# Moving the spread of a quantization scale from TensorE and ScalarE to DMA, in a fused attention and 4-bit feed-forward kernel

## What was changed

- The scales of 13 units (4, 6, 8 and 10 to 19) are no longer spread by TensorE. s_late holds, for each unit, its row (2 pieces of 1024 interleaved values, 4 KB) on the eight partitions i, i+16, ...; one DMA from SBUF to SBUF copies each of them to 16 partitions of s_bc (128 rows of 4 KB, 512 KB a unit). SyncE issues it behind the load of the next unit and behind the weigh of unit v-4.
- Units 0 to 3, 5, 7 and 9 are still spread by TensorE: 14 spreads instead of 40, from all 128 partitions at once. Eight of them stand ahead of unit 0; those of 5, 7 and 9 stand inside units 2, 4 and 6. None stands behind unit 6.
- s_bc is held with nibbles interleaved by the layout of the scales, so ScalarE copies contiguously.
- ScalarE's loop takes the shift of unit u+3 first, then the turned h, SiLU and hidden, and the hold last. The transposes of h use three banks in rotation.
- The scales load ahead of the context (they stood ahead of its fifth part); their powers are computed earlier, and three bursts of 12 idle matmuls stand between the attention products.
- The words of a unit are contiguous in HBM and load in one DMA (before: two).

The diff is cut to the order of the work, the sends, the spreads and the holds; left out are the layouts on the host, the masks and the split of the scales (two strided operations a tile instead of one a block).

```diff
+LANE = 16
+LANES = P // LANE
+ROW = NIBS * BANK
+EARLY = 4
+QUARTER = ROW // 4
+EARLY_LANES = [(0, 2), (1, 3), (4, 6, 8, 10), (5, 7, 9, 11)]
+S_TILES = 2
...
-FIRST_SPREADS = 2
-HOSTED = {0: [2], 1: [3], 2: [4, 5]} | {u: [u + 3] for u in range(3, NU - 3)}
-AFTER_PART = {(0, 0): [(0, 1), (1, 1)], (0, 1): [(2, 0)], (0, 2): [(2, 1)], (2, 0): [(4, 0)], (2, 1): [(4, 1)],
-              (2, 2): [(5, 0), (5, 1)]}
-AFTER_PART |= {(u, p): [(HOSTED[u][0], p)] for u in HOSTED if u not in (0, 2) for p in range(PIECES)}
-LATE_SPREAD = 15
...
+SPREADS = [(0, 0, 6, 1), (1, 0, 7, 1), (0, 1, 2, 1), (1, 1, 3, 1), (2, 0, 6, 2), (2, 1, 2, 2), (3, 0, 6, 2), (3, 1, 2, 2),
+           (5, 0, 6, 2), (5, 1, 4, 2), (7, 0, 6, 2), (7, 1, 4, 2), (9, 0, 6, 2), (9, 1, 4, 2)]
+SPREAD_NO = {(v, piece): e for e, (v, piece, _, _) in enumerate(SPREADS)}
+SPREAD_UNITS = sorted({v for v, *_ in SPREADS})
+SENT_UNITS = [v for v in range(NU) if v not in SPREAD_UNITS]
+EARLY_SPREADS = 8
+HOSTED = {v - 3: v for v in SPREAD_UNITS if v >= EARLY}
...
+WARM_BETWEEN = 12
...
+def spread_after(e):
+    _, _, b0, n = SPREADS[e]
+    return max([i + 1 for i, (_, _, c0, m) in enumerate(SPREADS[:e]) if c0 < b0 + n and b0 < c0 + m], default=0)
...
-            return 3 if i < ONE_BANK_TURNS else 4 + i % 2
+            return 3 + i % TURN_BANKS
...
-            def load_half(u, half):
-                if u >= RAW_SLOTS and half == 0:
+            def load(u):
+                if u >= RAW_SLOTS:
                     sp.wait_ge(nib_ok, u - RAW_SLOTS + 1)
-                n = flat(u) // 2
-                sp.dma_start(raw[:, u % RAW_SLOTS, n * half:n * half + n],
-                             packed[:, UNIT_AT[u] + n * half:UNIT_AT[u] + n * half + n]).then_inc(raw_in[u % RAW_SLOTS], 16)
+                words = packed[P * UNIT_AT[u]:P * (UNIT_AT[u] + flat(u))].rearrange("(p n) -> p n", p=P)
+                sp.dma_start(raw[:, u % RAW_SLOTS, 0:flat(u)], words).then_inc(raw_in[u % RAW_SLOTS], 16)
+            def send_scales(v):
+                if v == SENT_UNITS[0]:
+                    sp.wait_ge(s_lo_ok[LATE_S], NIBS)
+                sp.wait_ge(weighed, weighed_to(v - S_SLOTS, 1))
+                i = v - EARLY
+                rows = s_late[i:P:LANE, :, :].rearrange("k i n -> k (i n)").rearrange("k (o n) -> k o n", o=1)
+                sp.dma_start(s_bc[:, v % S_SLOTS, :, :], rows.to_broadcast([LANES, LANE, PIECES * ROW])).then_inc(
+                    sent_in[v % S_SLOTS], 16)
...
+            sp.dma_start(s_raw[EARLY_S], scales[:, ROW:ROW + QUARTER]).then_inc(scales_in[EARLY_S], 16)
+            sp.dma_start(s_raw[LATE_S], scales[:, 0:ROW]).then_inc(scales_in[LATE_S], 16)
             ctx_rows = ctx_in.rearrange("(k p) n -> p k n", p=P)
             for i, (t, c0, c1) in enumerate(CTX_PARTS):
                 if i == 1:
                     sp.dma_start(ident[:, :], ident_in).then_inc(ident_in_s, 16)
-                if i == 4:
-                    sp.dma_start(s_raw[:, 0:2, :], scales[:, 0:2, :]).then_inc(scales_in[0], 16)
-                    sp.dma_start(s_raw[0:P // 2, 2, :], scales[0:P // 2, 2, :]).then_inc(scales_in[1], 16)
                 sp.dma_start(ctx_land[:, t, c0:c1], ctx_rows[:, t, c0:c1]).then_inc(ctx_in_s[i], 16)
             for u in range(NU):
-                for half in range(2):
-                    load_half(u, half)
+                load(u)
                 if u == RAW_SLOTS:
                     sp.dma_start(ident16[:, :], ident16_in).then_inc(ident16_in_s, 16)
+                if u - 1 in SENT_UNITS:
+                    send_scales(u - 1)
+            if NU - 1 in SENT_UNITS:
+                send_scales(NU - 1)
...
-                n = UNITS[v][1]
-                b0, b1 = spread_banks(v, piece)
-                act.wait_ge(spread_ok, spread_no(v, piece) + 1)
+                n = NIBS * UNITS[v][1]
+                e = SPREAD_NO[v, piece]
+                _, _, b0, banks = SPREADS[e]
+                act.wait_ge(spread_ok, e + 1)
                 if v >= S_SLOTS:
                     act.wait_ge(weighed, weighed_to(v - S_SLOTS, piece))
-                dst = s_bc[:, v % S_SLOTS, piece, 0:n, :]
-                dst = (dst if piece else dst.bitcast(BF16)).rearrange("p n j -> p j n")
-                nc.scalar.copy(dst, ps[:, b0:b1 + 1, 0:n]).then_inc(held_ok, 1)
+                dst = s_bc[:, v % S_SLOTS, piece, 0:n]
+                src = ps[:, b0:b0 + banks, :].rearrange("p b n -> p (b n)")[:, 0:n]
+                nc.scalar.copy(dst if piece else dst.bitcast(BF16), src).then_inc(held_ok, 1)
...
-            for i in range(3, len(CTX_PARTS)):
+            scale_ctx(3)
+            scale_ctx(4)
+            act.wait_ge(scales_in[EARLY_S], 16)
+            act.wait_ge(fac_ok, 1)
+            scales_hi(EARLY_S)
+            scale_ctx(5)
+            hold_scales(0, 0)
+            hold_scales(1, 0)
+            for i in range(6, len(CTX_PARTS)):
                 scale_ctx(i)
-            act.wait_ge(scales_in[0], 16)
-            act.wait_ge(scales_in[1], 16)
-            act.wait_ge(fac_ok, 1)
-            scales_hi(0)
             shift(0)
-            hold_scales(0, 0)
-            scales_hi(1)
-            hold_scales(1, 0)
-            scales_hi(2)
-            shift(1)
+            hold_scales(0, 1)
+            hold_scales(1, 1)
+            act.wait_ge(scales_in[LATE_S], 16)
+            scales_hi(LATE_S)
+            hold_scales(2, 0)
             act.wait_ge(about_ok, 1)
             for j in range(2):
                 nc.scalar.activation(xn.rearrange("p (t j c) -> p t j c", t=KC, j=KC)[:, half],
                                      x2[:, 0:D].rearrange("p (j t c) -> p t j c", j=KC, t=KC)[:, half], ACT.Identity,
                                      scale=l(ABOUT), bias=l(CENTRE)).then_inc(xn_ok, 1)
+            shift(1)
             for j in range(2):
                 act.wait_ge(x_turned, j + 1)
                 nc.scalar.copy(xT[:, 0, 4 * j:4 * j + 4, :].rearrange("p k t -> p (k t)"), ps[:, 4 + j, :]).then_inc(xT_hi, 1)
-            for v in range(FIRST_SPREADS):
-                hold_scales(v, 1)
+            hold_scales(2, 1)
+            shift(2)
             std(1)
             nc.scalar.activation(l(UNREAD), ones16[:, 0:1], ACT.Silu).then_inc(warm_ok, 1)
-            shift(2)
+            hold_scales(3, 0)
+            hold_scales(3, 1)
             act.wait_ge(rstd_ok, 1)
             act.wait_ge(outer_ok, 2)
             link(nc.scalar.activation(l(TMP), l(RSTD), ACT.Copy, scale=l(VAR)))
             nc.scalar.activation(l(SHR), l(RSTD), ACT.Copy, scale=k(SH)).then_inc(inner_ok, 1)
             turned = 0
             for u in range(NU):
-                for v in HOSTED.get(u, []):
-                    for piece in range(PIECES):
-                        hold_scales(v, piece)
-                    if v >= NIB_SLOTS:
-                        shift(v)
-                if u == 2:
-                    act.wait_ge(rbias_ok, 1)
-                    act.wait_ge(xn_ok, 2)
-                    nc.scalar.activation(x2[:, 0:D], x2[:, 0:D], ACT.Identity, bias=c(RBIAS)).then_inc(x_plus, 1)
+                if u + NIB_SLOTS < NU:
+                    shift(u + NIB_SLOTS)
                 for r in TURNS.get(u - 1, []):
                     hold_turned(turned)
                     turned += 1
                     silu(u // 2)
                 if u % 2 == 1 and 3 <= u < UP_UNITS + 3:
                     hidden_hi((u - 3) // 2)
+                if u in HOSTED:
+                    for piece in range(PIECES):
+                        hold_scales(HOSTED[u], piece)
+                if u == 5:
+                    act.wait_ge(rbias_ok, 1)
+                    act.wait_ge(xn_ok, 2)
+                    nc.scalar.activation(x2[:, 0:D], x2[:, 0:D], ACT.Identity, bias=c(RBIAS)).then_inc(x_plus, 1)
         @block.vector
         def _(dve):
...
+                    if u in SPREAD_UNITS:
+                        dve.wait_ge(held_ok, SPREAD_NO[u, piece] + 1)
+                    else:
+                        dve.wait_ge(sent_in[u % S_SLOTS], 16 * sent_to(u))
...
+            greatest()
+            dve.wait_ge(x_scaled, 1)
+            nc.vector.tensor_scalar(xn, xn.bitcast(I32), 255.0, Z1, ALU.min, ALU.subtract).then_inc(x_rounded, 1)
             clip_ctx(0)
-            dve.wait_ge(x_scaled, 1)
-            nc.vector.tensor_scalar(xn, xn.bitcast(I32), 255.0, Z1, ALU.min, ALU.subtract).then_inc(x_rounded, 1)
             clip_ctx(1)
+            powers_greatest()
+            powers_floor()
             turned_lo(0)
-            clip_ctx(2)
-            turned_lo(1)
-            clip_ctx(3)
-            greatest()
-            clip_ctx(4)
-            powers_greatest()
-            clip_ctx(5)
-            powers_floor()
             powers_bits()
             powers_inverse()
             powers_scaled()
-            clip_ctx(6)
+            turned_lo(1)
+            clip_ctx(2)
             hold_powers()
             step(factors(0))
```

(162 more changed lines are left out.)

72 lines of the change are left out of this document (31 added, 41 removed).

## The computation

```python
def fake_quant(x, scale, zp):
    q = jnp.clip(jnp.round(x / scale + zp), 0, 255)
    return (q - zp) * scale
def dequant_q40(w, s, out_features, in_features):      # GROUP = 64
    msb = w >> 4
    lsb = (w & 15 ^ 8) - 8
    g = jnp.concatenate([msb, lsb], axis=1).reshape(-1, GROUP)
    return (g.astype(s.dtype) * s[:, None]).reshape(out_features, in_features)
# x (2, 512, 1024), ctx (2, 1024, 1024), hidden 2752
x = x + matmul(fake_quant(layernorm(x)), fake_quant(ctx))
y = layernorm(x)
a = y @ dequant(w1, s1).T
b = y @ dequant(w3, s3).T
x = x + (silu(a) * b) @ dequant(w2, s2).T
```

## Baseline

| what | value |
|---|---|
| time, median of 3 runs | 170.41 us (170.21 to 171.88) |
| profiled execution, its own time | 172.57 us |
| its span, slowest core (range of cores) | 170.7 us (164.6 to 170.7) |
| TensorE matmul busy | 137.6 us (81%), 726 instructions |
| VectorE busy | 103.5 us (61%) |
| ScalarE busy | 113.2 us (66%), of it s_bc copies 48.8 us (40) |
| DMA queue of the loads | 23.06 MB, 42.6% of 16 engines' span |

### Its profile

How to read it: one execution, slowest core, us unless ns; L and a number is a source line. 1 busy time by engine, 2 the same in 40 slices (tenths; PEclk the granted TensorE clock), 3 DMA queues, 4 the chain that set the end, 5 groups by cost and what they waited for, 6 DMA issues and landing times. The chain is left out here.

```text
span 170.7 us, 1998 instructions; the slowest of 8 cores (164.6 to 170.7 us)
## 1 busy us (share of the span) xinstructions
PE 137.6 (81%) x726; PEld 59.5 (35%) x726; DVE 103.5 (61%) x117; ACT 113.2 (66%) x117; POOL 5.1 (3%) x24
## 2 busy tenths in 40 slices
PE   0929399582999999999999949499529969897792
PEld 0923146341533333333334323233105424332240
DVE  0839556874884938989949829910695206805222
ACT  3483757899949999787777776638606276636810
POOL 1520020000000000000000000000000000000000
PEclk9999957998589999999999999879985899999999
DMA  5999999954242776455634740200400100000011
GB/s 192 234 280 305 299 355 303 307 185 138 111 132 116 245 245 226 158 164 195 244 88 163 246 120 2 61 0 0 123 0 22 43 0 0 0 0 0 4 61 61
DMA packets 8152, 23.18 MB, mean 136 GB/s; under 512 B 1040, under 2 KB 2448, under 8 KB 8144
## 3 DMA queue, kind: packets, MB, share of 16 engines
q1 hardware_dynamic: 8144, 23.06, 42.6%
HBM read 22.53 MB, written 0.52 MB: 135 GB/s over the span
## 5 line engine op out<-in xcount | busy, mean ns | idle before, releaser
L623 DVE TENSOR_TENSOR wdq<-nibs,s_bc 128x4096 f16<-128x4096 int16 (+3 forms) x48 | 74.5, 1597 | 18.8 <-ACT nibs L395 11.1
L408 ACT CAST s_bc<-ps 128x1024 bf16<-128x1024 f32 (+3 forms) x40 | 48.8, 1242 | 38.0 <-PE ps L788 37.9
L824 PE MATMUL ps<-wdq,xT 128*128 128x512 f16 (+1 forms) x288 | 67.2, 381 | 0.4 <-ACT xT L467 0.3
L824 PEld LDWEIGHTS ps<-wdq,xT 128*128 128x128 f16 x288 | 26.4, 101 | 34.2 <-issue 8.3
L824 PE MATMUL ps<-wdq,hT 128*128 128x512 f16 x132 | 34.4, 405 | 0.0
L395 ACT ACTIVATE nibs<-raw 128x2048 int32<-128x2048 int32 (+3 forms) x20 | 31.8, 1590 | 0.0
L788 PE MATMUL ps<-s_parts,picks 32*128 32x512 bf16 (+3 forms) x80 | 15.2, 389 | 9.1 <-ACT s_bc L408 4.0
L649 DVE TENSOR_TENSOR late<-late 128x512 f16<-128x512 f32 (+2 forms) x7 | 3.9, 568 | 28.4 <-ACT late L422 28.4
L824 PEld LDWEIGHTS ps<-wdq,hT 128*128 128x128 f16 x132 | 12.1, 100 | 16.8 <-issue 4.4
L854 PE MATMUL ps<-ident,late 128*128 128x128 f16 x66 | 6.7, 255 | 8.6 <-ACT hT L430 8.6
L741 PE MATMUL ps<-hT,aT 128*128 128x512 f16 x32 | 10.1, 472 | 4.4 <-DVE hT L539 2.6
(11 more groups left out here) (78 smaller groups left out, 46.8 us busy)
## 6 DMA issues: line engine op xcount, KB each, us to landing
raw<-in_packed SPq DMA_DIRECT2D x28, 512.0 KB, 5.3
wdq<-in_ctx SPq DMA_DIRECT2D x7, 512.0 KB, 9.8
raw<-in_packed SPq DMA_DIRECT2D x4, 256.0 KB, 3.4
raw<-in_packed SPq DMA_DIRECT2D x4, 192.0 KB, 14.0
x<-in_x SPq DMA_DIRECT2D x1, 514.0 KB, 3.4
late<-in_scales SPq DMA_DIRECT2D x1, 512.0 KB, 11.6
wdq<-in_ctx SPq DMA_DIRECT2D x2, 256.0 KB, 14.7
raw<-in_packed SPq DMA_DIRECT2D x4, 128.0 KB, 2.1
```

The costliest lines, as they stand in the source:

```text
L408: nc.scalar.copy(dst, ps[:, b0:b1 + 1, 0:n]).then_inc(held_ok, 1)
L623: nc.vector.tensor_tensor(dst, src, by.to_broadcast([P, k1 - k0, NIBS * n]), ALU.mult).then_inc(weighed, 1)
L824: ins = nc.tensor.matmul(ps[:, acc_bank(u), 0:n], turned[:, row, tile + kk, :], w, start=begin, stop=end)
```

## Expected

The prediction took TensorE to bound the up units, and its waits on ScalarE to cost idle time in the down units. Its sum was 170.4 - 4.4 - 12.4 = 153.6, forecast as 154 us, range 148 to 163.

## On the chip

Faster: a run takes 15.5% less time than it did.

| | before | changed |
|---|---|---|
| median | 171.14 us (4 runs) | 146.92 us (144.58 to 147.50, 4 runs) |
| ratio | | 0.845, 95% interval 0.836 to 0.854 |
| profiled execution, its own time | 172.57 us | 144.58 us |
| its span, slowest core | 170.7 us | 142.8 us |

The medians take in executions in which the cores of one die ran at a lower clock and longer, while every ratio, with its interval, is formed without these; the changed kernel's 0.845 rests on 144.58 and 144.59 us.

The account below looks back on a forecast made before the run.

Parts of the forecast that it names:

- the term of the down units: Down units: 8 of TensorE's 11.4 us idle time goes, plus 13 spread pairs at 0.34 us (4.4 us), 12.4 us.
- Most of it falls away since the holds are gone and three banks turn.: Down units: without 18.3 us of ScalarE holds and with three banks, 8 of 11.4 us of TensorE idle time goes.
- In the up units 4.4 us.: Up units, bound by TensorE: 38 spread matmuls fall to 12, about 13 pairs at 0.34 us, 4.4 us saved.
- The start gives or takes 1 us.: Start: still bound by the context's arrival; earlier powers and warm matmuls change it by 1 us either way.
- 6.8 MB more DMA is hidden.: DMA queue: the added copies take a further 12.6%, hidden by about three units of slack for each send.
- The feared 26 us of slow copies: Rival: slow copies make VectorE wait 2 us in each of 13 units, about 179 us; slower by over 1%: 0.09.

## Review

### Why the prediction was wrong

The forecast was 154 us with a range of 148 to 163, faster with 0.87; the kernel took 146.92. The direction and the stage that paid most were right. The size was not: the term of the down units, 12.4 us, measured 23.2.

**The main cause of the outcome is that the scale copies no longer stand ahead of other work in ScalarE's program.** In the kernel before, ScalarE took both scale copies of unit u+3 (which wait for spreads inside unit u) and a shift before it copied the turned h out of PSUM and before SiLU and the hidden values; TensorE's next transposes and some of its spreads waited for these. With only that order changed, and every spread and copy still done, the kernel before went from 170.4 to 152.8 us (ratio 0.898). With ScalarE's scale copies left out instead, and the order as it was, it took 152.3 us. So either cure gives 17.6 to 18.0 us, of a gain of 24.2, and the order alone needs no DMA and no third bank for the turns. The changed kernel has both cures; with the old order it wasn't run, so which of them acts there isn't separated. With TensorE's spreads left out as well, the kernel before took 139.7 us: beyond the order, the copies by DMA pay through TensorE's spread matmuls.

**"In the down units 12.4 us: 8 of 11.4 us of idle time and 4.4 of spreads."** This step failed. From unit 10 to the last matmul TensorE went from 66.7 to 43.5 us, 23.2 less. The order alone gives 17.2 of it (66.7 to 49.45): all 11.4 of idle time, of which the sum took 8 without saying why the rest should stay, and 5.8 more. Of the 5.8 the timeline shows some 4.6 as matmuls and transposes at a lowered clock behind two of the waits, of 2.18 and 3.86 us; the rest isn't traced. Behind the first of them eight matmuls took 3.23 us, the next eight 1.97:

```profile
109.42 1.03 PE L854 MATMUL ps<-ident,late 128*128 128x128 f16 x8 [2.18 <-ACT hT L430]
110.25 3.23 PE L824 MATMUL ps<-wdq,xT 128*128 128x512 f16 x8
...
113.73 1.97 PE L824 MATMUL ps<-wdq,xT 128*128 128x512 f16 x8
```

The granted clock of 0.83 to 0.85 between 110 and 140 us stood in the profile before, and the sum left it out. When the gaps went, the clock was 1.0 there. The spreads were worth 6.0 us (49.45 to 43.47), since a pair costs 0.43 us with the restart of the weight matmuls behind it, and not the 0.34 that the chain of waits gives to the pair alone, and 14 pairs stood there. A unit took 6.26 us with two pairs in it (first fence, the kernel before, 62.26 to 68.52) and takes 5.40 without (second, the changed kernel):

```profile
62.26 1.98 PE L824 MATMUL ps<-wdq,xT 128*128 128x512 f16 x8
64.17 0.39 PE L788 MATMUL ps<-s_parts,picks 32*128 32x512 f16 x2
64.49 3.77 PE L824 MATMUL ps<-wdq,xT 128*128 128x512 f16 x16
68.19 0.39 PE L788 MATMUL ps<-s_parts,picks 32*128 32x512 bf16 x2
68.52 1.98 PE L824 MATMUL ps<-wdq,xT 128*128 128x512 f16 x8
```
```profile
101.98 5.56 PE L831 MATMUL ps<-wdq,xT 128*128 128x512 f16 x24
107.38 5.57 PE L831 MATMUL ps<-wdq,hT 128*128 128x512 f16 x24
```

**"Most of it falls away since the holds are gone and three banks turn."** The wait was read rightly, and taking the holds away does cure it. But their 36 us of work on ScalarE was nearly free: it ran beside TensorE, and leaving it out brought no more time than moving it. The third bank wasn't needed, since the waits fell away with the old ones.

**"In the up units 4.4 us."** The number came out, 4.15 us from unit 2 to unit 10 (55.35 to 51.20), by two misses that cancel. At full clock the same changed code took 46.86 us in a later session, 8.5 less than before: twelve pairs of spreads at 0.43 us are 5.2, a wait of 2.2 us for the turned h (before 104 us, and left out of the sum) is gone, and so are some 1.2 us at the start of unit 2, whose first eight matmuls took 3.1 us at a granted clock of 0.59. In the measured outcome TensorE's clock was at 0.81 for stretches of about 12 us in the up units on all cores. That was unforeseen and cost 4.3 us of this stage; the same code without it takes 142.0 us, ratio 0.825.

**"The start gives or takes 1 us."** Unit 2 starts 0.55 us earlier (45.48 to 44.93), but that is luck: two changes, of 6.0 and 6.5 us, nearly cancel. Unit 0 starts 6.0 us later (32.91 to 38.89). The attention's result reaches VectorE 3.6 us later (27.08 to 30.69 us), and the last spreads ahead of unit 0 wait 1.6 us for a scale copy. Units 0 and 1, which took 12.6 us, take 6.0. Before, TensorE waited 4.0 us inside unit 1 for a hold, as spreads of units 2 and 3 were hosted in units 0 and 1, and ran the next matmuls at a lowered clock. In the changed kernel, the chain through units 0 and 1 is without it:

```profile
41.75 0.61 PE L788 MATMUL ps<-s_parts,picks 32*128 32x512 bf16 x2 [3.98 <-ACT s_bc L408]
...
45.48:48.60 3.12, 3.12 (x10) 0.59 0.00 0
```
```profile
38.46 0.60 PE L795 MATMUL ps<-s_early,picks 128*128 128x256 f16 x4 [1.60 <-ACT s_bc L413]
38.89 4.40 PE L831 MATMUL ps<-wdq,xT 128*128 128x192 f16 x48
44.93 2.12 PE L831 MATMUL ps<-wdq,xT 128*128 128x512 f16 x8 [1.64 <-DVE wdq L638]
```

The first fence is the kernel before, with the wait and then the first part of unit 2 (us, TensorE busy, granted clock, DMA share, GB/s); the second is the changed one, with all 48 matmuls of units 0 and 1 in 4.4 us.

**"6.8 MB more DMA is hidden."** In the measured outcome, yes: the queue's share went from 42.6% to 68.1%, VectorE waits 12.6 us for copies, and behind the start of unit 2 TensorE has no wait for it. The feared 26 us of slow copies didn't come. At full clock, in a later session, there is little slack left. The chain of work that ended last (section 4 of the page, slowest core) runs through TensorE in the measured outcome (first line) and through the copies at full clock (second and third; so it does on four of the eight cores), and TensorE waits 2.2 us ahead of the last units (fourth):

```profile
PE 74%; DMA 7%; ACT 7%; DVE 6%; issue 2%; SPq 1%; DVEq 0%
```
```profile
DMA 55%; DVE 20%; PE 8%; issue 7%; ACT 6%; SPq 2%; DVEq 0%
DMA s_bc<-s_late 47%; DVE wdq L638 13%; DMA wdq<-in_ctx 8%; PE ps L753 5%; ACT wdq L383 2%; DVE late L657 2%; ACT s_bc L413 1%; PE ps L831 1%; ACT nibs L399 1%; ACT late L471 1%; DVE x L709 1%; PE ps L761 1%; DVE hT L550 1%; DVE stats L531 
...
PE ps L831 <- DVE wdq L638: 2.2, 2, 1.3
```

The time lost by it is small. With 11 copies left out the changed kernel took 140.6 us; on the same chip, with every copy made and only the bursts of idle matmuls left out, it took 140.25.

What brings the clock of 0.81 is open. The code alone doesn't, since the same code ran at 1.00 in a later session. Whether something in it is needed is not known: the kernel before had 1.00 in the up units, but whether on the same chip isn't on record. The Trainium skill, page "TensorE: Matmul & The Clock Gate", section "Seeing it yourself", names a third state of 13/16 of the clock, 1.95 GHz, once three cores of a die run dense matmuls. With that rule this trace agrees in the value, 0.81. But all eight cores were equally dense in the later session and stayed at 1.00, so the measurement decides that density alone doesn't bring it.

### What to carry over

Before work is moved to another engine to cure a wait, move it within its own program: ask which short copy another engine waits for, and whether longer work that could run later stands ahead of it. Price an inserted matmul by the period of the loop with and without it, not by its own row. Price a wait with the lowered clock behind it. Count the matmuls of a merged row by shape before a stage is said to begin. And where an effect shows in the clock, run the unchanged kernel beside the variants on one chip before a cause is named.

### What the runs showed of the hardware

- The same program on all eight cores had stretches at a granted clock of 0.81 in one session and none in another: 146.9 and 142.0 us, a larger difference than the copies or the bursts made.
- ScalarE's copy of 128x1024 from PSUM takes 1.32 us into interleaved 2-byte places (before) and 1.01 us into contiguous ones (changed).
- An SBUF to SBUF DMA that reads 8 partitions and writes 128 rows of 4 KB rode beside the weight loads at about their price. The queue moved 29.86 MB at a share of 68.1% of 142.8 us, where without these copies it moved 23.06 MB at 42.6% of 170.7 us: 3.3 and 3.2 us of 16 engines' time for each MB. At full clock the share was 72.9% of 140.7 us, 3.4 us for each MB.
- Behind waits of 2.18, 3.05, 3.86 and 3.98 us TensorE's next eight matmuls of 512 columns took 3.1 to 3.6 us; behind another wait of 2.17 us they took 1.96, as in an unbroken stream.
